# Decoder layer: the weighted sum of self-attention issued in two pieces for each block, in place of four

### Which function is being tuned?

```python
# x (4, 512, 128); 16 heads of 8; P = 256
def _L0_attn_ref(x, Wq, bq, Wk, bk, Wv, bv, Wo, bo, rel_key):
    q = split_heads(x @ Wq + bq); k = split_heads(x @ Wk + bk); v = split_heads(x @ Wv + bv)
    scores = jnp.einsum('bhid,bhjd->bhij', q, k)
    rel = jnp.einsum('bhid,pd->bhip', q, rel_key)
    rel_idx = jnp.clip(j - i + p - 1, 0, p - 1)
    bias = jnp.take_along_axis(rel, rel_idx, axis=3)
    logits = jnp.where(causal, (scores + bias) * scale, -jnp.inf)
    attn = jax.nn.softmax(logits, axis=-1)
    out = jnp.einsum('bhij,bhjd->bhid', attn, v)          # the weighted sum
    return out.transpose(0, 2, 1, 3).reshape(b, s, e) @ Wo + bo
x = x + _L0_attn_ref(_layernorm(x), ...)                  # self-attention
x = x + _L0_xattn_ref(_layernorm(x), ctx_1024, ...)       # attention to 77 context tokens
x = x + _L0_ffn_ref(_layernorm(x), ...)                   # 8 experts, 2 chosen, and a shared one
```

### What was edited?

The four pieces of a block's weighted sum, one in each of the steps 2, 3, 4 and 5 of the next block, become two pieces of double size: heads 0 and 1 of each quadrant in step 2, heads 2 and 3 in step 4. The matmuls, their order among themselves and the semaphores are the same.

```diff
@@ -1482,8 +1482,9 @@
                 scores(s)
                 if s >= 2:
                     transpose_weights(s - 2)
-                if g and 2 <= u <= 5:
+                if g and u in (2, 4):
                     attend_block(g - 1, u - 2)
+                    attend_block(g - 1, u - 1)
                 b, n = divmod(g, TB)
                 f = b - 1
                 if b == 0 and n == 3 and u in KEY_STEPS:
```

### Where does the old version spend its time?

How to read it: one execution, slowest core, us unless ns; L and a number is a source line. 1 busy time by engine, 2 the same in 40 slices (tenths; PEclk the granted TensorE clock), 3 DMA queues, 4 the chain that set the end, 5 groups by cost and what they waited for, 6 DMA issues and landing times.

```text
span 519.3 us, 17140 instructions
## 1 busy us (share of the span) xinstructions
PE 458.9 (88%) x7304; PEld 276.1 (53%) x7304; DVE 344.5 (66%) x679; ACT 260.9 (50%) x780; POOL 171.0 (33%) x91
## 2 busy tenths in 40 slices
PE   0768999999999998999998999757889898999997
PEld 0344555555645655655645556545445443575665
DVE  4974787656885778866788866745356757657543
ACT  0134646756555655466447466302335456555553
POOL 7237465331450395233293420581043000001000
PEclk9889999999999999999999999965669989999999
DMA  8112000000000000000000000000000004212241
GB/s 280 52 50 64 10 16 23 22 7 21 25 24 1 24 3 26 21 23 3 25 3 22 4 3 3 3 1 0 1 2 0 2 1 162 92 74 100 105 166 39
DMA packets 17465, 19.49 MB, mean 38 GB/s; under 512 B 1659, under 2 KB 14575, under 8 KB 17263
## 3 DMA queue, kind: packets, MB, share of 16 engines
q1 hardware_dynamic: 17391, 18.41, 10.7%
HBM read 16.17 MB, written 2.16 MB: 35 GB/s over the span
## 4 chain that ended last, share of the span: by engine, by line
PE 67%; DVE 19%; ACT 6%; issue 5%; DMA 2%; POOL 1%; SPq 0%; DVEq 0%; ACTq 0%; POOLq 0%
PE psT L1386 13%; PE psS L1357 13%; PE psO L1326 8%; PE psS L1367 7%; PE psT L1735 5%; PE psS L1718 4%; DVE neg_max L988 4%; ACT prob L630 3%; PE psT L1464 3%; PE psS L1572 3%; DVE x_max L1110 2%; DVE stat L801 2%; DVE x_max L1100 1%; DVE prob L1232 1%; PE psM L1411 1%
## 5 line engine op out<-in xcount | busy, mean ns | idle before, releaser
L630 ACT ACTIVATE prob<-psS,neg_max 128x208 f32<-128x208 f32 (+23 forms) x256 | 121.9, 481 | 119.3 <-DVE neg_max L988 119.0
L431 POOL TENSOR_TENSOR stat<-stat,pack_a_sb 128x4 f32<-128x4 f32 (+2 forms) x17 | 65.2, 3834 | 211.1 <-DVE stat L834 135.6
L988 DVE TENSOR_REDUCE neg_max<-psS 128x2 f32<-128x672 f32 (+23 forms) x128 | 91.9, 718 | 63.8 <-PE psS L1367 61.5
L1386 PE MATMUL psT<-pack_a_sb,prob 128*128 128x128 f32 (+4 forms) x640 | 101.0, 284 | 9.8 <-ACT pt_diag L594 5.4
L1386 PEld LDWEIGHTS psT<-pack_a_sb,prob 128*128 128x128 f32 (+4 forms) x640 | 62.9, 131 | 56.7 <-issue 29.3
L1357 PE MATMUL psS<-k_v,q_both 64*32 64x336 f32 (+23 forms) x2048 | 87.9, 400 | 2.8 <-ACT prob L630 1.6
L1367 PE MATMUL psS<-rel_shifted,q_both 36*32 36x268 f32 (+16 forms) x2048 | 71.0, 335 | 0.0
L465 POOL TENSOR_TENSOR q_both<-qT,pack_a_sb 128x1024 f32<-128x1024 f32 x16 | 31.5, 1969 | 86.7 <-PE psS L1367 78.9
L683 ACT ACTIVATE prob<-psS 77x2048 f32<-77x2048 f32 x16 | 30.0, 1872 | 40.8 <-PE psS L1572 40.8
L630 ACT ACTIVATION_READ_ACCUMULATOR prob<-psS,neg_max 128x1 f32 x256 | 50.4, 197 | 0.0
L1367 PEld LDWEIGHTS psS<-rel_shifted,q_both 36*32 36x32 f32 x2048 | 36.8, 108 | 24.6 <-issue 17.5
(11 more groups left out here) (178 smaller groups left out, 603.7 us busy)
## 6 DMA issues: line engine op xcount, KB each, us to landing
q_rep<-q_scratch SPq DMA_DIRECT2D x128, 32.0 KB
k_v<-w_scratch SPq DMA_DIRECT2D x8, 512.0 KB, 5.2
q_both<-w_scratch SPq DMA_DIRECT2D x8, 512.0 KB, 5.3
pack_b_sb<-pack_b_dram SPq DMA_DIRECT2D x1, 1641.5 KB, 8.9
X<-x_dram SPq DMA_DIRECT2D x4, 256.0 KB, 5.0
q_scratch<-qT SPq DMA_DIRECT2D x4, 256.0 KB, 2.0
out_dram<-X SPq DMA_DIRECT2D x4, 256.0 KB, 2.3
pack_a_sb<-pack_a_dram SPq DMA_DIRECT2D x1, 535.0 KB, 4.0
```

What stands on the lines that cost most here:

```text
L431: nc.gpsimd.tensor_tensor(st[:, 5, 0:groups], st[:, 2, 0:groups], ca["root"][0:parts, 0:groups], ALU.pow).then_inc(seeded, 1)
L630: ins = nc.scalar.activation(prob[:, s % 4, half, 0:wide], psS[:, 2 * (s % 2) + half, 0:wide], ACT.Exp, bias=neg_max[:, s % 2, half:half + 1],
L988: v.tensor_reduce(neg_max[:, s % 2], psS[:, 2 * (s % 2):2 * (s % 2) + 2, 0:wide], AX_X, ALU.max, negate=True).then_inc(max_ready, 1)
L1386: ins = nc.tensor.transpose(psT[0:w, k % 2, at:at + T], prob[:, s % 4, half, j * T:j * T + w], ident)
```

### How fast was the old version?

| | before |
|---|---|
| time, median of 3 runs | 522.6 us (522.41 to 524.65) |
| the profiled execution: its time / its span | 521.18 us / 519.3 us |
| granted TensorE clock, mean | 0.949 |
| TensorE (PE) busy | 458.9 us (88%) |
| TensorE weight loads (PEld) | 276.1 us (53%) |
| VectorE (DVE) busy | 344.5 us (66%) |
| ScalarE (ACT) busy | 260.9 us (50%) |
| GpSimd (POOL) busy | 171.0 us (33%) |
| chain that ended last | PE 67%, DVE 19%, ACT 6%, issue 5% |

### Did it help?

Slower: a run takes 1.8% more time than it did.

| | before | after |
|---|---|---|
| median beside each other, 10 runs each | 522.5 us | 526.7 us (523.99 to 533.06) |
| a second comparison, 29 and 12 runs | 522.9 us | 529.0 us (524.57 to 532.99) |
| profiled execution: time / span | 521.18 / 519.3 us | 533.12 / 531.3 us |
| granted TensorE clock of the profiled one | 0.949 | 0.936 |

The change made the kernel slower: the ratio is 1.018 with a 95% interval of 1.011 to 1.025 in the first comparison and 1.012 (1.007 to 1.017) in the second.

What follows compares the result with a forecast made beforehand. TensorE was taken to bound the kernel where the change acts. Savings of 3.3 us against 1.8 us of stalls and 0.9 us in block 0 gave -0.6 us: 522.0 us, from 519.0 to 525.5.

Steps and rivals of the forecast that it cites:

- The fixed cost of a piece: Each start of a weighted-sum piece costs about 0.13 us whatever its size, besides 0.028 us for each matmul.
- The stall that opens in block 3: Step 6, transposes waiting for a ScalarE copy: about 0.35 us once step 5 loses its piece of 16 matmuls, worth 0.57 us.
- the emptied steps would cost 1.8 + 0.9 = 2.7 us: Steps 3 and 5 without filler: 1.8 us for five stalls like block 3's, 0.9 us in block 0.
- the 3.3 us that I counted as saved: Two piece starts fewer in each of 15 blocks give 3.9 us, counted as 3.3 us.
- the 0.6 us between 3.9 and 3.3: Taken off the saving because some blocks have pieces in time that is not TensorE's.
- 0.9 us for block 0 in all: Rough allowance for block 0, whose steps are short beside ScalarE's part once the piece is gone.
- The clock: TensorE's granted clock, read as 1.00 to 0.99 from 64 to 345 us; no term for a change in it.
- The way to the other side that I named: Short steps 3 and 5 stall 0.25 us twice in 15 blocks more: 526 us; slower by over 0.5% had chance 0.20.

### Why was the prediction wrong?

I forecast 522.0 us, no measurable difference, in a range of 519.0 to 525.5. Measured were 526.7 us beside 522.5, and 529.0 beside 522.9 in a second comparison.

**The main cause is the empty step 5, not the joining.** With only the last of the four pieces put back into step 5, and the first two still joined in step 2, the kernel took 521.6 us beside 524.6 us of before; at the same granted clock that is 4.2 us less than with the change, although it gives up 15 of the 30 joinings. The trace shows the same: from the first scores to the last output projection, with the block at half clock left out, this kernel took 1.4 us less than before, and the changed one 2.6 and 2.1 us more in its two profiles. A second part is TensorE's clock: over all runs the changed kernel's mean granted clock was 0.943 and before's 0.948, worth about 2.0 us at the 4.2 us for each 0.01 that 131 executions show. At the same clock the change costs 2.8 us.

**The fixed cost of a piece, about 0.13 us: right.** I worked it out from a piece of 8 matmuls in 0.35 us and one of 24 in 0.80 us. Joined pairs took 0.57 us in place of 0.70, and 1.45 in place of 1.60. The Trainium skill, "TensorEngine Tiling (Array Packing)", Key Properties, says that a change of the tiling mode, and not of the tile alone, drains TensorE; the pieces (128x32) stand between operations of other shapes, and that would put such a cost at the change from one to the other. The trace agrees as far as it goes: the cost shows once for a run of pieces and not again between two of them.

**The stall that opens in block 3: right.** I forecast about 0.35 us in step 6 of block 3 once the piece in step 5 is gone, from a slack of 0.2 us at ScalarE's copy. The second half of the transposes came some 0.4 us late. That this wait would come was right; block 3 of the later batches still lost nothing in all (70.1 us for three and not 70.5). With the piece back in step 5 such a block took 22.92 us and not 23.35.

**That the emptied steps would cost 1.8 + 0.9 = 2.7 us, less than the 3.3 us that I counted as saved: wrong; this is the step that failed.** Thirty joinings at 0.13 to 0.15 us save about 4 us, so a kernel that ends 2.8 us above before at the same clock has lost some 7 us, an estimate from these figures. I took a piece as worth its time nearly everywhere: the 0.6 us between 3.9 and 3.3 was all that I allowed for places where TensorE waits. In step 5 it stood where TensorE had to wait in any case:
- In block 2 of two later batches VectorE is held by an operation of 2.5 us. The piece of 0.35 us lay within TensorE's wait for it and was free. Moved ahead of it, it is paid for, and its old place is only more wait, 1.60 us and not 1.21.
- In batch 0 the step's next matmuls wait for a ScalarE copy of the inverted sums; that wait grew from 0.21 to 1.22 us. The copy starts 2.08 us after the row sums' matmuls in both kernels, so that the piece of 32 matmuls had filled time that is there anyhow.
- At the end of block 0 ScalarE first idled 2.74 us through the double piece and then could not keep up through three short steps: 0.47 us of wait at the start of the next block, counted in block 2. Whether the empty step 5 or the double piece in step 4 makes this one, no run tells apart. I had allowed 0.9 us for block 0 in all, a guess, and looked at no wait beyond the block's end.

In the trace the blocks show it: two blocks 2 took 41.2 us and not 39.6, the last two blocks of batch 0 38.1 us and not 36.8, while blocks 1, 3 and 0 of the later batches together were 1.1 us shorter. With four single pieces kept in blocks 2 and 0, the two blocks 2 were back at 39.6 us. One loss isn't step 5's: the first changed block, block 1 of batch 0, took 0.5 us more, with a new wait of 0.73 us for ScalarE's exponentials in step 6, and it did so too (0.60 us of wait) with the last piece back in step 5.

**The clock: left out.** The prediction had the granted clock at 1.00 to 0.99 in this stage and took that to be so after. In both profiled executions of the changed kernel the first block of batch 1 ran in large part at half clock for 10.2 us, 22.1 us in place of 17.9, where the same joined pieces at full clock cost 0.2 us. It came in three of the four profiles (two of the changed kernel, one with pairs only in batch 0) in which TensorE had waited 1.22 us in a stretch of small matmuls about 2 us earlier, and in none of the four where that wait was 0.21 us (the kernel before, pairs only in blocks 1 and 3, pairs only in batches 1 to 3, last piece in step 5). The fourth profile with the long wait, pieces in the same steps but not joined, kept the full clock there.

Shorter falls, of 3.4 us, came at other places: with pairs only in batches 1 to 3, 1.2 us after a wait of 1.62 us in block 2 of batch 2, and with the pieces not joined 1.6 us after a wait of 1.45 us in a block 2. Waits of 1.60 and 1.62 us at that place in the changed kernel brought none. So all five profiles of kernels that leave step 5 of block 2 or block 0 empty show a fall before the stage's last piece, and the three others (the kernel before, pairs only in blocks 1 and 3, last piece in step 5) show none, while no single wait foretells it.

The Trainium skill, "TensorE: Matmul & The Clock Gate", A second HAM failure mode: psum-queue depth-cycling, tells of a bf16 kernel whose clock swung because TensorE paused briefly but often between groups of matmuls. The traces agree in that no long pause preceded the fall of 10.2 us, 1.22 us being the longest wait in that block; they differ in that it is one wait and not many. Whether the wait is the cause stays open: with pairs in batch 0 alone the profiled run had the stretch, yet the mean clock of its 12 runs equalled that of before, and no run took away the wait alone. So how much of the 2.0 us this one stretch carries isn't settled; the rest of the difference in clock lies after self-attention, where the profiled executions vary from run to run.

**The way to the other side that I named**, waits in the short steps of all blocks and 526 us, came nearest: the time was that, but not the place. In the later batches blocks 1 and 3 lost nothing on balance; it was step 5 of blocks 2 and of batch 0 and the end of block 0, and the clock. That its time was met is in part luck, as it left the clock out.

### What carries over to other kernels?

Filler work has the price of its place. Before moving a piece, find for each place whether the engine waits shortly after it: there the piece is free, and moving it elsewhere costs its time, less what joining saves. Where work is to be joined, join it in a place that was bound by its own engine already and leave the pieces that fill a wait: here that turned 2.8 us of loss into 1.4 us of gain at the same clock.

### What did the runs show of the hardware that I had not expected?

A stretch of self-attention that had the full granted clock in the kernel before lost it for 10.2 us about 2 us after a wait of 1.22 us among small matmuls (in the whole profiled span 55 us at half clock before, 69 and 72 us after). Two other kernels lost it for 3.4 us, 1.2 and 1.6 us after the end of a wait of 1.62 and 1.45 us, and each had another such wait without a fall. Across 131 executions of seven kernels with nearly the same work, the time went with the mean granted clock at 4.2 us for each 0.01, and most of the spread of one kernel's runs (before: 516 to 529 us where the clock is known) goes with it; without it, differences of 1 to 3 us between these kernels would not be seen.
